# Normalising the local attention probabilities on two engines instead of one

**Trace summary.** How to read it: one execution, slowest core, us unless ns; L and a number is a source line. 1 busy time by engine, 2 the same in 40 slices (tenths; PEclk the granted TensorE clock), 3 DMA queues, 4 the chain that set the end, 5 groups by cost and what they waited for, 6 DMA issues and landing times. The chain is left out here.

```text
span 1383.6 us, 30939 instructions
## 1 busy us (share of the span) xinstructions
PE 1223.4 (88%) x7526; PEld 1041.7 (75%) x7526; DVE 1054.6 (76%) x2435; ACT 862.3 (62%) x3067; POOL 644.6 (47%) x438
## 2 busy tenths in 40 slices
PE   4369999999999999999999999997489957899991
PEld 2258888888888888888888888886367856788881
DVE  5857888888888888888888787784976548866662
ACT  1338888888888888888887888884123324433330
POOL 4524444444444444444444444441507747866662
PEclk7689999999999999999999999998599978999996
DMA  7042101011110101111000000000105455666667
GB/s 225 31 155 63 35 27 33 27 33 31 29 36 27 33 27 33 28 31 36 27 14 3 0 0 0 0 0 30 48 1 174 155 164 160 120 108 112 110 109 208
DMA packets 75075, 85.71 MB, mean 62 GB/s; under 512 B 14097, under 2 KB 69522, under 8 KB 74642
## 3 DMA queue, kind: packets, MB, share of 16 engines
q1 hardware_dynamic: 57346, 62.32, 15.2%
q0 software_dynamic: 14448, 19.31, 8.0%
q10 hardware_dynamic: 3232, 3.46, 0.7%
HBM read 61.57 MB, written 38.43 MB: 72 GB/s over the span
## 5 line engine op out<-in xcount | busy, mean ns | idle before, releaser
L1029 POOL TENSOR_TENSOR prob<-prob,inv 128x1024 f32<-128x1024 f32 x64 | 153.9, 2405 | 267.6 <-DVE inv L897 267.6
L787 ACT ACTIVATE prob<-psum,nmx,rstd_q 128x256 f32<-128x256 f32 (+1 forms) x512 | 255.3, 537 | 0.0
L653 PE MATMUL psum<-w_split,h_now 128*128 (+1 forms) x384 | 157.8, 411 | 8.7 <-DVE h_now L951 8.1
L1033 POOL TENSOR_TENSOR rstd<-ms_eps,half_const 128x4 f32<-128x4 f32 x64 | 88.6, 1384 | 162.1 <-DVE ms_eps L865 162.1
L1509 POOL DMA_INDIRECT acc<-y_out,xs_t x79 | 122.7, 1553 | 84.1 <-DMA acc<-y_out,xs_t 44.4
L767 ACT ACTIVATE squares<-qk_tok 128x128 f32<-128x128 f32 x512 | 152.2, 305 | 7.4 <-DVE qk_tok L858 7.2
L655 PE MATMUL psum<-w_split,h_now 128*128 (+1 forms) x384 | 152.1, 396 | 0.0
L654 PE MATMUL psum<-w_split,h_now 128*128 (+1 forms) x384 | 152.0, 396 | 0.0
L700 PEld LDWEIGHTS psum<-probT,v_ring 128*128 128x128 f32 x1024 | 120.7, 193 | 13.2 <-ACT probT L801 13.0
L700 PE MATMUL psum<-probT,v_ring 128*128 128x128 f32 x1024 | 128.5, 279 | 0.0
L653 PE MATMUL psum<-keys,qT 128*128 128x386 f32 x256 | 121.7, 476 | 0.0
(11 more groups left out here) (277 smaller groups left out, 3700.5 us busy)
## 6 DMA issues: line engine op xcount, KB each, us to landing
xs<-in_pads SPq DMA_DIRECT2D x45, 273.0 KB, 3.4
xs_t<-xs SPq DMA_DIRECT2D x79, 136.5 KB, 2.5
x_acc<-in_w_ex SPq DMA_DIRECT2D x9, 608.0 KB, 3.9
w_stage<-in_w_groups SPq DMA_DIRECT2D x48, 96.0 KB, 1.9
stage<-in_w_ex SPq DMA_DIRECT2D x7, 608.0 KB, 4.4
sh_raw<-in_w_sh SPq DMA_DIRECT2D x1, 2304.0 KB, 9.0
acc<-in_pads SPq DMA_DIRECT2D x1, 2176.0 KB, 10.1
x_acc<-in_x SPq DMA_DIRECT2D x2, 1024.0 KB, 14.4
```

Of the source, the lines that this page charges most:

```text
L653: t.matmul(out, lhs[1], rhs[0], start=start, stop=False)
L787: ins = a.activation(prob[:, h, lo:hi], psum[:, SC_BANK + h, lo:hi], ACT.Exp, bias=nmx[:, c, h:h + 1], scale=rstd_q[:, h:h + 1], accum_out ...
L1029: g.tensor_tensor(prob[:, :, at], prob[:, :, at], bc(inv[:, 0, :], 2, 2 * P), ALU.mult).then_inc(s["prob_ready"], 1)
L1033: g.tensor_tensor(rstd[:, 0, :], ms_eps[:, 0, :], half_const[:, 0:HG], ALU.pow).then_inc(s["rstd_ready"], 1)
```

**Old kernel.**

| | before |
|---|---|
| median of three runs | 1385.86 us |
| profiled execution, own time | 1385.39 us |
| its span | 1383.6 us |
| TensorE matmul busy | 1223.4 us (88%) |
| VectorE busy | 1054.6 us (76%) |
| ScalarE busy | 862.3 us (62%) |
| GpSimd busy | 644.6 us (47%) |
| busy from 300 to 700 us: TensorE, VectorE, ScalarE, GpSimd | 396.18, 339.99, 332.71, 172.63 us |
| mean of one GpSimd normalisation, 128x1024 | 2405 ns, 64 times |

**Task.**

```python
ls = jnp.einsum('bhsd,bhtd->bhst', q, lk) * scale
d = pos[:, None] - pos[None, :]
lmask = (d >= 0) & (d <= WIN)                       # WIN = 128
lattn = jax.nn.softmax(jnp.where(lmask, ls, -1000000000.0), axis=-1)
ctx_l = jnp.einsum('bhst,bhtd->bhsd', lattn, lv)
...
merged = 0.5 * (ctx_c + ctx_l)                      # ctx_c: the same queries on 128 pooled entries and a sink
```

**Change tried.** ScalarE normalises the local probabilities of heads 0 and 1 with two activations, right after it has copied the factor of q; GpSimd does heads 2 and 3 in one operation of half the size. The turning of the local blocks now waits for both.

```diff
+                        if parts[0] == 2:
+                            pe.wait_ge(s["ent_prob"], u + 1)
+                        else:
+                            pe.wait_ge(s["prob_ready"], u + 1)
+                            pe.wait_ge(s["prob_own"], u + 1)
...
+                    def normalise(u):
+
+                        act.wait_ge(s["inv_ready"], u + 1)
+                        for h in range(HG // 2):
+                            ins = a.activation(prob[:, h, 0:2 * P], prob[:, h, 0:2 * P], ACT.Identity, scale=inv[:, 0, h:h + 1])
+                        ins.then_inc(s["prob_own"], 1)
...
                         keep_rstd(u)
+                        if prev:
+                            normalise(u - 1)
                         if weights:
                             split_weights(u + 1)
...
-                        g.tensor_tensor(prob[:, :, at], prob[:, :, at], bc(inv[:, 0, :], 2, 2 * P), ALU.mult).then_inc(s["prob_ready"], 1)
+                        heads = slice(HG // 2, HG)
+                        g.tensor_tensor(prob[:, heads, at], prob[:, heads, at], bc(inv[:, 0, heads], 2, 2 * P), ALU.mult).then_inc(s["prob_ready"], 1)
```

More of the change, by code:

```diff
@@ L558, in build @@
                      "qk_biased qk_squared ms_ready rstd_ready rstd_kept swap_ready rot_own rot_added rot_ready k_turned q_turned k_high k_ready q_high qk_ready v_out v_placed "
-                     "scored max_done nmax_ready exps_done inv_ready sink_kept prob_ready ent_prob p_turned p_ready p_low ctx_done ctx_ready ctx_low "
+                     "scored max_done nmax_ready exps_done inv_ready sink_kept prob_ready ent_prob prob_own p_turned p_ready p_low ctx_done ctx_ready ctx_low "
                      "out_done acc_done")
@@ L680, in turn_probs @@
                     def turn_probs(u, parts, nxt2=True):
-                        pe.wait_ge(s["ent_prob" if parts[0] == 2 else "prob_ready"], u + 1)
+                        if parts[0] == 2:
[3 more added lines that the diff above has]
+                            pe.wait_ge(s["prob_own"], u + 1)
                         if nxt2 and parts[0] != 2:
@@ L848, in _ @@
                     run_steps(act, step)
+                    normalise(NU - 1)
                     probs_evac(NU - 1)
```

**After the run.** The edit saved 1.2% of the run time.

The changed kernel takes 1370.58 us, the median of four runs (1368.66 to 1372.64), against 1386.95 us (four runs, 1384.79 to 1388.57). The ratio is 0.9883 with a 95% interval of 0.9861 to 0.9905: 16.4 us faster. The profiled execution took 1372.64 us, its span is 1370.6 us.

What follows compares the result with a forecast made beforehand. TensorE was taken to bound an attention step at 13.21 us; a net 0.1 to 0.3 us in each of some 46 steps, 5 to 13 us, and nothing in the last 16, gave 1377 us, range 1371 to 1386.

Steps and rivals of the forecast that it cites:

- Main cause: Attention loop: VectorE's 192-column weight subtraction, 0.92 us against 0.41 us for 256 columns elsewhere, is held until GpSimd's normalisation ends.
- The length of the hold: Weight subtraction in the attention loop: should fall from 0.92 to about 0.35 us, shortening the step's dependences by some 0.55 us.
- GpSimd's half: GpSimd's normalisation with half the elements: 2.40 us become about 1.2 us, ending near 499.2 instead of 500.39.
- the ring: Attention step: exponentials, VectorE to k's mean square, GpSimd scaling k, TensorE turning it, ScalarE evacuating; some 0.55 us shorter.
- What ScalarE costs: Two 256-column activations: 0.3 to 0.6 us per step, mostly absorbed; up to 0.2 us may reach TensorE's context matmuls.
- TensorE's floor: Attention loop: 13.21 us a step, the pace of the last 16 steps, against 13.47 us; TensorE can give back 0.3 us.
- In the last 16 steps nothing changes: Last 16 attention steps, which prepare no weights: TensorE sets the pace at 13.21 us, so no gain.

**Why the direction was forecast rightly and the size too small.**

The forecast was 1377 us with a range of 1371 to 1386 us; 1370.58 us lies just below it. The kernel became faster mainly because GpSimd's shorter normalisation no longer holds up VectorE's 192-column weight subtraction, which fell from 920 to 358 ns: that took 0.30 us (13.48 to 13.18 us) off all but the first two of the 46 steps with weight preparation, 13.2 us in all. What failed in the forecast is the floor that it took TensorE to set, 13.21 us a step: that was too high, so the gain of those steps was capped and the steps behind them were put at nothing, where they gave 1.0 us. The end of attention was left out as well, which gave 1.9 us.

**Main cause: right, and shown.** The forecast said that the subtraction is held until GpSimd's normalisation ends, and that this lies in a ring of dependences that sets the step: exponentials, VectorE's work in order, GpSimd's scaling of k, TensorE's turning of k, the next exponentials. Before, the subtraction ended 0.22 us behind GpSimd. With a further GpSimd operation that reads SBUF and writes a scratch area right behind the shortened normalisation, the subtraction took 862 ns, again ended 0.22 us behind GpSimd, the step went from 13.18 to 13.68 us and the kernel to 1396.42 us. With GpSimd's normalisation short but its result reported later than before the change, the step stayed at 13.17 us and the kernel at 1372.68 us. The Trainium skill, SBUF — State Buffer, section "Who interferes with whom", says that a VectorE instruction with two inputs in SBUF and a GpSimd instruction that reads SBUF exclude each other, and that the one issued first blocks the other. By that rule the subtraction, with two inputs in SBUF and issued second, waits; the trace agrees, with 0.22 us from GpSimd's end to the subtraction's end.

**The length of the hold: right; GpSimd's half: too short.** The forecast shortened the ring by 0.55 us. With GpSimd's half alone and no work on ScalarE, the subtraction ended 2.33 us after the start of VectorE's reciprocal of the sums instead of 2.90 us: 0.57 us. GpSimd's half was to take about 1.2 us and took 1.55 us. That cost nothing in the loop, since it still ends 0.41 us before the subtraction begins.

**What ScalarE costs: wrong place.** It was to reach TensorE's context matmuls (probabilities times values) by up to 0.2 us. These wait 0.2 us per step for the turned probabilities in both kernels. The 0.91 us of activations pushed ScalarE's copy of the weights back by 0.32 us instead, and VectorE's subtraction needs that copy: 0.27 us of the ring went there, and 2.33 became 2.60 us.

**TensorE's floor: too high.** The forecast took the 13.21 us of the last 16 steps as what TensorE needs, and so let at most 0.3 us through, with 0.1 to 0.3 us left per step. But in those steps, too, TensorE stood 0.15 to 0.19 us for the scaled k before the change: 13.21 us was a pace of the ring. With GpSimd's half alone a step takes 13.12 us, and there TensorE no longer waits for the scaled k. So the ring's 0.30 us, 0.57 less 0.27, came through whole in the changed kernel, 13.2 us over 46 steps, where the middle of the forecast was about 9. That 0.30 us is also the forecast's upper bound is chance: it stood there for what TensorE could give back.

**"In the last 16 steps nothing changes": wrong.** There the rotation's first product, also with two inputs in SBUF, was the held one: 956 ns before, 691 ns after. The step fell from 13.21 to 13.14 us, about 1.0 us in all, and rose to 13.40 us with the further GpSimd operation.

**Left out: the end of attention.** After the last step TensorE has no other work left that would hide the normalisation, so its 0.85 us show in full. Another 1.0 us is in the context matmuls, 3.31 us before and 2.29 us after: TensorE's granted clock over them was 0.53 before and 0.82 after, between the level of 1.2 GHz (0.50) that it had in the 2.6 us ahead of them both times and that of 2.4 GHz. Before, TensorE had stood 0.95 us for the local probabilities, after it 0.24 us. The shorter wait alone does not explain the clock. With the result reported late the wait was 1.11 us and these matmuls took 3.28 us, and with GpSimd's half alone there was no wait and they took 1.95 us; but with three heads on GpSimd the wait was 0.21 us and they took 3.09 us. So the cause of this 1.0 us stays open.

By the end of attention the trace shows 16.1 us that the change can have brought (13.2, 1.0 and 1.9 us); the medians differ by 16.4 us.

**What to carry to other kernels.**

When an operation of one engine takes more than double what its size takes elsewhere and ends a fixed time behind another engine's operation, suspect a shared way into the memory, and look for it in what the slow operation lies on, not in what the moved work feeds. Moving work off GpSimd then pays up to the point where VectorE asks next, and no further: with three of four heads left there a step took 13.14 us, with two 13.18 us, since ScalarE, which took the others over, then came later with the copy of the weights that VectorE needs. Before a pace is called an engine's floor, check that this engine waits for nothing in that stretch; here a wait of 0.15 to 0.19 us stood in the rows.

**What was not expected of the hardware.**

A GpSimd power of 4 columns takes 1.00 us but does not hold VectorE for that time: where one was put right behind the shortened normalisation, it ran from 503.38 to 504.38, and the subtraction with two SBUF inputs ran under it from 503.83 in 0.36 us. The Trainium skill, SBUF — State Buffer, section "SBUF: two separate sides", has the block last for the whole instruction; for this power, which reads SBUF, the measurement says otherwise.

The block seems to work in the other direction too. GpSimd's normalisation of 512 columns took 1.55 us where its other product of the same shape takes 1.04 us: it begins about 0.05 us behind VectorE's product for the pooled entries, which takes 0.69 us and has two inputs in SBUF. Two, three and four heads took 1.55, 1.98 and 2.40 us, so each head costs 0.43 us and some 0.7 us do not go with the columns. A wait for VectorE's product would explain most of these, and with it why half the columns did not halve the time; no run moved the two apart, so this is not shown.
